# GpSimd's clearing behind the first norm, loads in order of use, and the split of maxima one maximum earlier

## The chip, the cores and the metric

The program runs on all 8 cores of one Trainium2 chip, four cores to a die. Sixteen sequences are divided among them, two for each core, and the cores do not talk to each other. The metric is the time in microseconds (us) of the slowest core for one execution; several executions give a median. TensorE is called PE in the profile, VectorE DVE, ScalarE ACT, GpSimd POOL, SyncE SP.

## The reference

One block of a transformer, for 16 sequences of 112 tokens of width 320 in 20 heads of 16, in fp32. LayerNorm, self attention and its output projection, LayerNorm, cross attention over 375 context tokens of width 192, LayerNorm, and a gated feed-forward network of inner width 1280, each with its residual:

```python
h1 = _ln(x, n1_g, n1_b)
x = _attn(h1, h1, q1, k1, v1, o1_w, o1_b, heads) + x
h2 = _ln(x, n2_g, n2_b)
x = _attn(h2, context, q2, k2, v2, o2_w, o2_b, heads) + x
h3 = _ln(x, n3_g, n3_b)
proj = h3 @ ff_w1 + ff_b1
a, g = jnp.split(proj, 2, axis=-1)
ff = a * jax.nn.gelu(g, approximate=False) @ ff_w2 + ff_b2
return ff + x
```

## The kernel before, in words

A core holds its two members (sequences) wholly in SBUF. The order of every engine's instructions is written out by hand, one stream for each engine; semaphores connect them. PSUM's eight banks are handed out by the table `USES`: each use has a name, a bank key and the names of the uses that must have been emptied before PE may write it. `psum.claim` on PE waits for these, `fill` and `empty` count. So the table decides which reader PE waits for, while it computes the same thing in the same order.

**The start.** SP issues the loads in a row: x of member 0, the identity, the weights of K and Q (`wkq_s`), then `wvo_s` (value weights in columns 0 to D, output weights behind them), `wkv_s` (the context's keys, their last 64 columns twice, and values), the context of both members, and `wqo_s`. DVE takes the statistics of the first norm (L828 to L832), POOL the power -0.5 (L1061), DVE scales into `z` (L836, and L840 for a copy of the last 64 columns), PE transposes (L284, the third transpose waits for the copy), and ACT (member 0) and DVE (member 1, L848) write `hT`, from which the projections of K and Q start (L313). Between these PE multiplies a tile of ones (L274), which nobody reads. POOL clears row 64 of four tiles after its second power (L1074, four memsets in a row): the last row of the biased third slice. These rows are first read by the product that makes the values of member 0, `v0` (L322), which waits for `zero_rows_set` and `wvo_loaded`. Member 0's context keys (`c00`, L330) wait for `ctx_loaded[0]` and `wkv_loaded`.

**Cross attention.** For each of ten groups `k` (five of each member, four heads each, each head in a 32-row quarter `r` of the PE), PE computes the scores once to find each query's maximum (`x{k}r{r}`, L393, one bank for each quarter, in the order 2, 3, 0, 1), DVE reduces each (L886), and PE computes the scores again in transposed form with the negated maximum added first (`s{k}a` and `s{k}b`: L405 adds the shift, L412 the scores). ACT takes exponentials (L749), and PE multiplies them with the values (`pc{k}`, L457). Maxima of two groups are turned together: DVE doubles them (L900), PE transposes (`tm1p`, L366), ACT rounds to bf16 (L739), and DVE writes the two-part `negmax` (L906, `split_negmax`), which empties the bank of `tm1p` and releases the shifts of groups 2p and 2p+1. `cross_scores(k, ahead)` lays maxima of a group `ahead` around the scores of `k`: quarters 2 and 3, the shift of `k`, some scores, quarters 0 and 1, the rest.

So for p = 2 the row of PE is: `cross_turn(2)`, `cross_values(2)`, then `cross_scores(4, 7)`, whose first instructions are `x7r2` and `x7r3` and the shift of group 4. DVE's row beside it is the four maxima of group 6, the split of `tm12`, and the four maxima of group 7. For p = 3 the same stands three numbers on: maxima of group 8, split of `tm13`, maxima of group 9. After `cross_scores(6, 9)` PE turns the heads of member 0 (`ta10`, `tb10`, L471).

Of the kernel before, what the change touches and what calls it, by code (L numbers as in the profile page):

```python
# [12 lines left out]
B, N, D = 16, 112, 320  # L13
PB = B // CORES
H, DH = 20, 16
CTX, J = 192, 375
# [15 lines left out]
TWICE = D + 64  # L32
# [110 lines left out]
def build(nc, x, ctx_t, wkq, wvo, wqo, wkv, w1, w2, o1_b, o2_b, b1, b2_rows, ln_cols, ident, out):  # L143
    with ExitStack() as top:
# [3 lines left out]
        def sem(name):  # L148
            return top.enter_context(nc.semaphore(name))
# [61 lines left out]
        z_doubled = sem("z_doubled")  # L211
# [9 lines left out]
        with nc.Block() as block:  # L221

            @block.sync
            def _(sp):
                def load_tiles(dst, src, rows, loaded):
                    sp.dma_start(dst[:, 0:rows // 128], src[0:rows // 128 * 128].rearrange("(k p) m -> p k m", p=128))\
                      .then_inc(loaded, 16)
                    sp.dma_start(dst[0:rows % 128, rows // 128], src[rows // 128 * 128:rows]).then_inc(loaded, 16)
# [17 lines left out]
                load_tiles(wvo_s, wvo, D, wvo_loaded)  # L246
                sp.dma_start(wvo_s[64:65, 2, D:2 * D], o1_b).then_inc(wvo_loaded, 16)
                load_wide(wkv_s, wkv, CTX, wkv_loaded)
                load_tiles(wkv_s[:, :, D:TWICE], wkv[:, 256:D], CTX, wkv_loaded)
                load_context(0)  # L250
                load_context(1)
# [18 lines left out]
            def _(pe):  # L270
# [282 lines left out]
                pe.wait_ge(wvo_loaded, 48)  # L553
# [4 lines left out]
                pe.wait_ge(wkv_loaded, 64)  # L558
# [7 lines left out]
                max_turn("tm00")  # L566
                context_values(0, 0)
# [20 lines left out]
                self_scores("sd1", 1, range(4))  # L588
                project_out(0, 0)
# [236 lines left out]
            def _(dve):  # L826
# [197 lines left out]
                for p in (2, 3):  # L1024
                    take_maxima_of(2 * p + 2)
                    split_negmax(f"tm1{p}")
                    take_maxima_of(2 * p + 3)
                    double_cross_maxima(p + 1)
# [29 lines left out]
            def _(pool):  # L1058
# [13 lines left out]
                pool.wait_ge(rstd_done, PB)  # L1072
# [52 lines left out]
```

## Time and profile before

| | |
|---|---|
| time, median of 3 | 128.93 us (128.83 to 129.24) |
| the profiled execution's own time | 128.54 us |
| its span on the slowest core (core 5) | 126.6 us |
| spans of the eight cores | 125.8 to 126.6 us |
| PE busy | 120.5 us, 95% |
| DVE busy | 60.6 us, 48% |
| ACT busy | 42.2 us, 33% |
| POOL busy | 8.2 us, 6% |
| PE clock granted | full in all 40 slices |
| moved from HBM | 9.91 MB |

The span runs from the first to the last instruction of a core; the time lies 1.94 us above it in this execution. The chain that ended last is made of PE work for 85% of the span, of DVE work for 7% and of a transfer for 3%.

### The profile page before, as it was taken

The numbers are of one execution on the slowest core, as the hardware profiler recorded it, in microseconds if no ns is written. First come the engines' busy times: TensorE is split into PE (matmuls) and PEld (weight loads), VectorE is DVE, ScalarE is ACT, GpSimd is POOL, SyncE is SP. The second block draws the span as 40 slices with busy tenths as digits, with TensorE's granted clock in tenths as the row PEclk, the third lists the DMA queues.
The fourth block names the chain that finished last, engine by engine and source line by source line (L and its number), as shares of the span: only waits on it lengthen the run. The fifth ranks groups of instructions, "written<-read, shape, count | busy, mean of one in ns | idle before, by whom it ended". The sixth has DMA issues, their size and how long they took to land.

```text
span 126.6 us, 3161 instructions; the slowest of 8 cores (125.8 to 126.6 us)
## 1 busy us (share of the span) xinstructions
PE 120.5 (95%) x1344; PEld 88.4 (70%) x1344; DVE 60.6 (48%) x166; ACT 42.2 (33%) x97; POOL 8.2 (6%) x19
## 2 busy tenths in 40 slices
PE   5979999999999999999999999999999999999990
PEld 1258565658476865678788787788887987878860
DVE  3574248404736519868597875460437220230111
ACT  4030441264243240437666756272311021111010
POOL 0291000000001000100000000030004000000000
PEclk9999999999999999999999999999999999999999
DMA  3999995000079998039700000000000000001001
GB/s 84 194 231 247 206 258 110 0 0 5 3 249 303 265 230 193 13 67 236 268 0 5 0 5 5 0 0 5 0 0 0 5 0 0 0 0 51 0 0 45
DMA packets 5631, 10.39 MB, mean 82 GB/s; under 512 B 1132, under 2 KB 4530, under 8 KB 5234
## 3 DMA queue, kind: packets, MB, share of 16 engines
q1 hardware_dynamic: 5346, 10.04, 32.0%
q8 instruction: 11, 0.18, 0.6%
q10 hardware_dynamic: 272, 0.15, 0.4%
q14 instruction: 2, 0.02, 0.0%
HBM read 9.91 MB, written 0.29 MB: 81 GB/s over the span
## 4 chain that ended last, share of the span: by engine, by line
PE 85%; DVE 7%; DMA 3%; issue 1%; ACT 1%; POOL 1%; DVEq 0%
PE ps L514 14%; PE ps L322 11%; PE ps L537 9%; PE ps L412 7%; PE ps L393 6%; PE ps L457 6%; PE ps L330 5%; PE ps L313 5%; PE ps L524 5%; PE ps L497 3%; DVE mx L886 3%; DMA x<-in_x 3%; PE ps L471 2%; PE ps L384 2%; PE ps L443 2%; PE ps L405 2%
## 5 line engine op out<-in xcount | busy, mean ns | idle before, releaser
L749 ACT ACTIVATE probs<-ps 125x672 f32<-125x672 f32 (+2 forms) x28 | 18.9, 702 | 17.1 <-PE ps L412 9.1
L886 DVE TENSOR_REDUCE mx<-ps 112x1 f32<-112x375 f32 x40 | 19.5, 541 | 5.5 <-PE ps L393 5.5
L514 PEld LDWEIGHTS ps<-hT,w_s 128*128 128x128 f32 x128 | 17.7, 192 | 1.5 <-issue 0.6
L514 PE MATMUL ps<-hT,w_s 128*128 128x112 f32 (+1 forms) x128 | 18.6, 296 | 0.0
L393 PE MATMUL ps<-k2T,q2T 32*112 32x375 f32 x80 | 15.3, 504 | 0.0
L412 PE MATMUL ps<-q2T,k2T 32*125 32x112 f32 x240 | 14.1, 272 | 0.0
L944 DVE SCALAR_TENSOR_TENSOR uT<-ps,b_s,gl 128x112 f32<-128x112 f32 (+1 forms) x16 | 5.1, 357 | 18.9 <-ACT gl L765 18.9
L765 ACT ACTIVATE gl<-ps,b_s 128x112 f32<-128x112 f32 (+1 forms) x16 | 5.2, 374 | 26.5 <-PE ps L524 26.5
L412 PEld LDWEIGHTS ps<-q2T,k2T 32*125 32x125 f32 x240 | 13.4, 183 | 0.0
L537 PE MATMUL ps<-w_s,uT 128*112 128x320 f32 x40 | 12.2, 444 | 0.0
L1061 POOL TENSOR_TENSOR rstd<-var_eps,neghalf 112x1 f32<-112x1 f32 x6 | 3.5, 576 | 88.5 <-DVE var_eps L832 88.5
L537 PEld LDWEIGHTS ps<-w_s,uT 128*112 128x112 f32 x40 | 6.6, 177 | 3.3 <-issue 0.3
L330 PE MATMUL ps<-ctxT,wkv_s 128*128 128x375 f32 (+1 forms) x24 | 8.6, 488 | 0.0
L457 PE MATMUL ps<-probs,v_s 125*17 125x112 f32 x240 | 7.7, 261 | 0.2
L322 PE MATMUL ps<-wkv_s,ctxT 128*125 128x320 f32 (+1 forms) x24 | 7.8, 445 | 0.1
L274 PE MATMUL ps<-warm 128*128 128x512 bf16 (+1 forms) x18 | 5.9, 491 | 1.5 <-DVE warm L966 1.5
L393 PEld LDWEIGHTS ps<-k2T,q2T 32*112 32x112 f32 x80 | 5.7, 171 | 1.8 <-issue 1.4
L405 PE MATMUL ps<-negmax,row_of 32*125 32x336 bf16 x40 | 6.6, 332 | 0.2 <-ACT probs L749 0.2
L457 PEld LDWEIGHTS ps<-probs,v_s 125*17 125x17 f32 x240 | 5.3, 97 | 1.9 <-issue 0.8
L524 PE MATMUL ps<-hT,w_s 64*128 64x112 f32 (+1 forms) x64 | 6.3, 314 | 0.0
L313 PE MATMUL ps<-hT,wkq_s 128*128 128x224 f32 (+3 forms) x36 | 6.0, 371 | 0.2 <-DVE hT L848 0.2
L330 PEld LDWEIGHTS ps<-ctxT,wkv_s 128*128 128x128 f32 (+1 forms) x24 | 4.2, 189 | 2.1
(90 smaller groups left out, 144.6 us busy)
## 6 DMA issues: line engine op xcount, KB each, us to landing
w_s<-in_w SPq DMA_DIRECT2D x1, 2560.0 KB, 14.6
w_s<-in_w SPq DMA_DIRECT2D x1, 1600.0 KB, 9.5
w_s<-in_w SPq DMA_DIRECT2D x2, 640.0 KB, 17.8
wkq_s<-in_wkq SPq DMA_DIRECT2D x2, 320.0 KB, 5.3
wvo_s<-in_wvo SPq DMA_DIRECT2D x1, 640.0 KB
wqo_s<-in_wqo SPq DMA_DIRECT2D x2, 320.0 KB
ctxT<-in_ctx_t SPq DMA_DIRECT2D x2, 187.5 KB, 7.8
wkq_s<-in_wkq SPq DMA_DIRECT2D x2, 160.0 KB, 6.7
```

The lines of the kernel that those rows point to most:

```text
L313: mm = pe.matmul(ps[p:p + m, psum.bank(use), 0:T], wkq_s[k, kt, c:c + m], hT[k, kt], start=kt == 0, stop=kt == KT - 1)
L322: mm = pe.matmul(ps[0:count, psum.bank(use), 0:D], xT[0:r, kt], w[0:r, kt, w0:w0 + D], start=kt == 0, stop=kt == len(rows) - 1)
L330: mm = pe.matmul(ps[:, psum.bank(use), 0:J], wkv_s[0:r, kt, 128 * m:128 * m + 128], ctxT[0:r, b, kt], start=kt == 0, stop=kt == 1)
L393: mm = pe.matmul(ps[0:N, psum.bank(use), 0:J], q2T[rows_of(r), b, g], k2T[rows_of(r), b, g // 2], start=True, stop=True)
L405: pe.matmul(ps[0:JW, r, 0:JT * N], row_of[rows_of(r), k % 2:k % 2 + 1].broadcast_to([RG, JW]), negmax[rows_of(r), TURNS.index(f"tm1{k // 2 ...
L412: mm = pe.matmul(ps[0:JW, r, jt * N:jt * N + N], k2T[rows_of(r), b, g // 2, jt * JW:jt * JW + JW], q2T[rows_of(r), b, g], start=False, sto ...
L457: mm = pe.matmul(ps[RG * r:RG * r + VW, psum.bank(use), 0:N], v2s[:, b, jt, c], probs[0:JW, slot, r, jt * N:jt * N + N], start=jt == 0, st ...
L514: pe.matmul(ps[:, psum.bank(use) + half, j * w:j * w + w], w1_s[:, kt, half * F + 128 * (2 * i + j):half * F + 128 * (2 * i + j) + 128], h ...
L524: mm = pe.matmul(ps[:, psum.bank(use) + half, j * w:j * w + w], w1_s[p, 2, half * F + 128 * (2 * i + j):half * F + 128 * (2 * i + j) + 128 ...
L537: mm = pe.matmul(ps[0:N, psum.bank(use), 0:D], uT[:, b, i, j * N:j * N + N], w2_s[:, 2 * i + j], start=first and j == 0, stop=last and j == 1)
L749: psum.empty(act.activation(probs[0:keys, slot_of(name), 2 * half:2 * half + 2, 0:width], ps[0:keys, 2 * half:2 * half + 2, 0:width], ACT. ...
L886: psum.empty(dve.tensor_reduce(mx[:, maxima_of(f"tm1{k // 2}"), r, k % 2:k % 2 + 1], ps[0:N, psum.bank(use), 0:J], AX.X, ALU.max), use)
```

## The change

There are four edits. The first three are at the start, the last in cross attention.

1. POOL clears the four rows when DVE has finished both copies (`z_doubled` of both members) and no longer when POOL's own second power is done.
2. The loads are reordered. The value half of `wvo_s` comes first, then the key half of `wkv_s` with its copy, the context of member 0, the value half of `wkv_s`, the context of member 1, and the output half of `wvo_s` with its bias row last. Halves that came in one transfer come in two.
3. Semaphores follow: `wv_loaded` for `v0`, `wk_loaded` for the context keys, `wkv_loaded` only ahead of the first context values, `wvo_loaded` only ahead of the first output projection.
4. In groups 6 and 8 the split stands ahead of the last of the four maxima (quarter 1). Beside it banks are exchanged: `x7r3` takes the bank of `tm12` and `x7r0` that of `x6r1`; `x8r2` then follows `x7r0` and `x8r3` follows `x7r3`. Likewise `x9r3` takes the bank of `tm13`, `x9r0` that of `x8r1`, `tb10` follows `x9r0` and `pc5` follows `x9r3`.

```diff
-    ("x7r2", "b6", "x6r0"), ("x7r3", "b7", "x6r1"), ("s4a", "Sa", "s3a"), ("s4b", "Sb", "s3b"), ("x7r0", "b4", "tm12"),
-    ("x7r1", "b5", "pc2"), ("pc3", "b6", "x7r2"), ("x8r2", "b7", "x7r3"), ("x8r3", "b4", "x7r0"), ("s5a", "Sa", "s4a"),
+    ("x7r2", "b6", "x6r0"), ("x7r3", "b4", "tm12"), ("s4a", "Sa", "s3a"), ("s4b", "Sb", "s3b"), ("x7r0", "b7", "x6r1"),
+    ("x7r1", "b5", "pc2"), ("pc3", "b6", "x7r2"), ("x8r2", "b7", "x7r0"), ("x8r3", "b4", "x7r3"), ("s5a", "Sa", "s4a"),
...
-    ("x9r2", "b5", "x8r0"), ("x9r3", "b6", "x8r1"), ("s6a", "Sa", "s5a"), ("s6b", "Sb", "s5b"), ("x9r0", "b7", "tm13"),
-    ("x9r1", "b4", "pc4"), ("ta10", "b5", "x9r2"), ("tb10", "b6", "x9r3"), ("pc5", "b7", "x9r0"), ("s7a", "Sa", "s6a"),
+    ("x9r2", "b5", "x8r0"), ("x9r3", "b7", "tm13"), ("s6a", "Sa", "s5a"), ("s6b", "Sb", "s5b"), ("x9r0", "b6", "x8r1"),
+    ("x9r1", "b4", "pc4"), ("ta10", "b5", "x9r2"), ("tb10", "b6", "x9r0"), ("pc5", "b7", "x9r3"), ("s7a", "Sa", "s6a"),
...
-                load_tiles(wvo_s, wvo, D, wvo_loaded)
+
+                load_tiles(wvo_s[:, :, 0:D], wvo[:, 0:D], D, wv_loaded)
+                load_tiles(wkv_s[:, :, 0:D], wkv[:, 0:D], CTX, wk_loaded)
+                load_tiles(wkv_s[:, :, D:TWICE], wkv[:, 256:D], CTX, wk_loaded)
+                load_context(0)
+                load_tiles(wkv_s[:, :, TWICE:TWICE + D], wkv[:, D:2 * D], CTX, wkv_loaded)
+                load_context(1)
+                load_tiles(wvo_s[:, :, D:2 * D], wvo[:, D:2 * D], D, wvo_loaded)
                 sp.dma_start(wvo_s[64:65, 2, D:2 * D], o1_b).then_inc(wvo_loaded, 16)
-                load_wide(wkv_s, wkv, CTX, wkv_loaded)
-                load_tiles(wkv_s[:, :, D:TWICE], wkv[:, 256:D], CTX, wkv_loaded)
-                load_context(0)
-                load_context(1)
...
-                pe.wait_ge(wvo_loaded, 48)
+                pe.wait_ge(wv_loaded, 32)
                 pe.wait_ge(zero_rows_set, 4)
                 tokens("v0", member(0), wvo_s, 0, BIASED, N)
                 self_maxima(0)
                 pe.wait_ge(ctx_loaded[0], 32)
-                pe.wait_ge(wkv_loaded, 64)
+                pe.wait_ge(wk_loaded, 64)
...
+                pe.wait_ge(wkv_loaded, 32)
                 context_values(0, 0)
...
+                pe.wait_ge(wvo_loaded, 48)
                 project_out(0, 0)
...
                 for p in (2, 3):
-                    take_maxima_of(2 * p + 2)
+                    for r in (2, 3, 0):
+                        take_cross_maxima(2 * p + 2, r)
                     split_negmax(f"tm1{p}")
+                    take_cross_maxima(2 * p + 2, 1)
                     take_maxima_of(2 * p + 3)
...
-                pool.wait_ge(rstd_done, PB)
+
+                pool.wait_ge(z_doubled, PB)
                 for i, row in enumerate((wvo_s[64:65, 2, 0:D], wkv_s[64:65, 1], ctxT[64:65, :, 1], wqo_s[64:65, 2, 0:TWICE])):
```

The row of SP before, from the value weights to the context of member 1 (`ctxT` is the context, two rows for each member):

```order
L226 DMA wvo_s<-in_wvo 128x2x640
L228 DMA wvo_s<-in_wvo 64x640
L247 DMA wvo_s<-in_o_b 1x320
L234 DMA wkv_s<-in_wkv 128x2x320
L234 DMA wkv_s<-in_wkv 64x2x320
L226 DMA wkv_s<-in_wkv 128x64
L228 DMA wkv_s<-in_wkv 64x64
L238 DMA ctxT<-in_ctx_t 128x375
L239 DMA ctxT<-in_ctx_t 64x375
L238 DMA ctxT<-in_ctx_t 128x375
L239 DMA ctxT<-in_ctx_t 64x375
```

The same stretch of SP's row in the changed kernel, as far as the context of member 1:

```order
L226 DMA wvo_s<-in_wvo 128x2x320
L228 DMA wvo_s<-in_wvo 64x320
L226 DMA wkv_s<-in_wkv 128x320
L228 DMA wkv_s<-in_wkv 64x320
L226 DMA wkv_s<-in_wkv 128x64
L228 DMA wkv_s<-in_wkv 64x64
L238 DMA ctxT<-in_ctx_t 128x375
L239 DMA ctxT<-in_ctx_t 64x375
L226 DMA wkv_s<-in_wkv 128x320
L228 DMA wkv_s<-in_wkv 64x320
L238 DMA ctxT<-in_ctx_t 128x375
L239 DMA ctxT<-in_ctx_t 64x375
```

The context of member 0 moves from eighth to seventh place, and what stands ahead of it holds half of `wvo_s` and half of `wkv_s` less. Four transfers are added in all.

The row of DVE before, from the doubling ahead of group 6 to the first maxima of group 7 (`b4` to `b7` are banks, the maxima of a group come in the order of quarters 2, 3, 0, 1, and `negmax` is the split of `tm12`):

```order
L900 COPY mx<-mx 112x4x2 [waits b7_emptied]
L886 TENSOR_REDUCE mx<-ps 112x1 [waits b4_filled]
L886 TENSOR_REDUCE mx<-ps 112x1 [waits b5_filled]
L886 TENSOR_REDUCE mx<-ps 112x1 [waits b6_filled]
L886 TENSOR_REDUCE mx<-ps 112x1 [waits b7_filled]
L906 SCALAR_TENSOR_TENSOR negmax<-rounded,masks,ps 128x112 [waits rounded_done]
L886 TENSOR_REDUCE mx<-ps 112x1 [waits b6_filled]
L886 TENSOR_REDUCE mx<-ps 112x1 [waits b7_filled]
L886 TENSOR_REDUCE mx<-ps 112x1 [waits b4_filled]
```

The same stretch of DVE's row in the changed kernel:

```order
L905 COPY mx<-mx 112x4x2 [waits b7_emptied]
L891 TENSOR_REDUCE mx<-ps 112x1 [waits b4_filled]
L891 TENSOR_REDUCE mx<-ps 112x1 [waits b5_filled]
L891 TENSOR_REDUCE mx<-ps 112x1 [waits b6_filled]
L911 SCALAR_TENSOR_TENSOR negmax<-rounded,masks,ps 128x112 [waits rounded_done]
L891 TENSOR_REDUCE mx<-ps 112x1 [waits b7_filled]
L891 TENSOR_REDUCE mx<-ps 112x1 [waits b6_filled]
L891 TENSOR_REDUCE mx<-ps 112x1 [waits b4_filled]
L891 TENSOR_REDUCE mx<-ps 112x1 [waits b7_filled]
```

The split has moved up by one maximum, and the second and third maxima of group 7 now lie in the banks `b4` and `b7` in this order. PE's row has the same products in the same order. Only the banks that it waits for are others; here it is from `x7r2` to the first shift, before:

```order
L393 MATMUL ps<-k2T,q2T 112x375 [waits b6_emptied]
L393 MATMUL ps<-k2T,q2T 112x375 [waits b7_emptied]
L405 MATMUL ps<-negmax,row_of 125x336 [waits b4_emptied,Sa_emptied]
L405 MATMUL ps<-negmax,row_of 125x336
L412 MATMUL ps<-q2T,k2T 125x112 x4
```

and in the changed kernel:

```order
L396 MATMUL ps<-k2T,q2T 112x375 [waits b6_emptied]
L396 MATMUL ps<-k2T,q2T 112x375 [waits b4_emptied]
L408 MATMUL ps<-negmax,row_of 125x336 [waits b4_emptied,Sa_emptied]
L408 MATMUL ps<-negmax,row_of 125x336
L415 MATMUL ps<-q2T,k2T 125x112 x4
```

The second product's wait is now for the bank that the split empties, which is the bank that the shift behind it waits for as well.

## Rows read from the trace of the kernel before

**Rows 1.** Windows of core 5: busy us (x) of PE, PEld, DVE, ACT, POOL; PEclk, DMA share, GB/s.

```profile
15.00:20.00 5.00, 5.00 (x49) 3.17 (x46) 2.50 (x4) 2.82 (x8) 0.00 (x0) 1.00 1.09 244
110.00:120.00 10.00, 10.00 (x79) 8.38 (x78) 1.64 (x5) 1.20 (x4) 0.00 (x0) 1.00 0.06 16
```

**Rows 2.** Timeline of core 5, start: start us, us, engine, line, [idle before <-releaser].

```profile
6.00 0.45 DVE L836 TENSOR_SCALAR z<-x,mv,rstd 112x320 f32<-112x320 f32 x1
6.36 0.31 DVE L840 TENSOR_SCALAR z<-x,mv,rstd 112x64 f32<-112x64 f32 x1
6.89 0.56 DVE L836 TENSOR_SCALAR z<-x,mv,rstd 112x320 f32<-112x320 f32 x1 [0.22 <-POOL rstd L1061]
6.92 0.36 POOL L1074 MEMSET wvo_s<- 1x320 f32 x1
...
7.33 0.80 POOL L1074 MEMSET wkv_s<- 1x768 f32 x1
7.38 0.80 DVE L840 TENSOR_SCALAR z<-x,mv,rstd 112x64 f32<-112x64 f32 x1
...
7.56 0.25 PEld L284 LDWEIGHTS ps<-eye,z 112*128 112x128 f32 x2
...
8.19 0.72 POOL L1074 MEMSET ctxT<- 1x750 f32 x1
...
8.24 0.32 PE L284 MATMUL ps<-eye,z 112*128 112x112 f32 x1 [0.22 <-DVE z L840]
...
8.67 1.00 DVE L848 TENSOR_SCALAR hT<-ps,lnc 128x112 f32<-128x112 f32 x3 [0.49 <-PE ps L284]
...
9.21 6.00 PE L313 MATMUL ps<-hT,wkq_s 128*128 128x224 f32 x36 [0.22 <-DVE hT L848]
...
17.93 2.79 PE L330 MATMUL ps<-ctxT,wkv_s 128*128 128x375 f32 x8
```

**Rows 3.** Core 5, the tile ctxT, its issue at 9.0 us and its landing.

```profile
L239 SPq DMA_DIRECT2D ctxT<-in_ctx_t x1: 770/770/770, 9.0 to 9.0; - x1
...
DMA to landing us min/median/max: 8.7/8.7/8.7
```

**Rows 4.** Timeline of core 3, first product with the context.

```profile
17.72 1.53 PE L330 MATMUL ps<-ctxT,wkv_s 128*128 128x375 f32 x4 [0.29 <-DMA ctxT<-in_ctx_t]
```

**Rows 5.** Timeline of core 5, PE, cross_scores(2, 5).

```profile
62.42 0.57 PE L393 MATMUL ps<-k2T,q2T 32*112 32x375 f32 x2
62.46 0.35 PE L405 MATMUL ps<-negmax,row_of 32*125 32x336 bf16 x2
```

**Rows 6.** Timeline of core 5, PE, from cross_scores(4, 7) to ta10 and tb10.

```profile
67.21 0.88 PE L393 MATMUL ps<-k2T,q2T 32*112 32x375 f32 x3
67.66 0.35 PE L405 MATMUL ps<-negmax,row_of 32*125 32x336 bf16 x2
...
69.92 0.57 PE L393 MATMUL ps<-k2T,q2T 32*112 32x375 f32 x2
...
72.68 0.88 PE L393 MATMUL ps<-k2T,q2T 32*112 32x375 f32 x3
73.13 0.35 PE L405 MATMUL ps<-negmax,row_of 32*125 32x336 bf16 x2
...
74.69 0.76 PE L471 MATMUL ps<-eye,ot 128*112 128x128 f32 x5
```

**Rows 7.** Timeline of core 5, DVE, groups 6 and 7.

```profile
65.37 1.91 DVE L886 TENSOR_REDUCE mx<-ps 112x1 f32<-112x375 f32 x4
67.19 0.32 DVE L906 SCALAR_TENSOR_TENSOR negmax<-rounded,masks,ps 128x112 bf16<-128x112 bf16 x1
68.13 1.00 DVE L886 TENSOR_REDUCE mx<-ps 112x1 f32<-112x375 f32 x2 [0.61 <-PE ps L393]
69.29 1.00 DVE L886 TENSOR_REDUCE mx<-ps 112x1 f32<-112x375 f32 x2 [0.16 <-PE ps L393]
```

**Rows 8.** Timeline of core 5, ACT, the rounding of tm12.

```profile
66.51 0.27 ACT L739 ACTIVATE rounded<-ps 128x112 bf16<-128x112 f32 x1
```

More of the change, by code:

```diff
@@ L210, in build @@
             "stats_done", "aggr_done", "var_done", "rstd_done", "z_done"))
-        z_doubled = sem("z_doubled")
+        z_doubled, wv_loaded, wk_loaded = sem("z_doubled"), sem("wv_loaded"), sem("wk_loaded")
         doubled, rounded_done = sem("doubled"), sem("rounded_done")
```

## The prediction

> **What bounds the kernel now.** I read the windows first, a table of busy time by stretch. The reader is to see there that PE is busy for 5.00 of 5 us and 10.00 of 10 us, at full granted clock, while DVE has 2.50 and 1.64 us in the same stretches [rows 1]. The order of PE's work does not change, and no product is added or removed. So only two things can move the time: how early PE starts its real work, and how long it stands inside the chain for somebody else. I looked for both in the timeline, at the start and in cross attention, since a busy figure with modelled ends hides short stands.
>
> At the start the chain goes over DVE: the scaled z of member 1, its doubled columns, the third transpose at 8.24, the columns of hT at 8.67, and the first projection at 9.21, each of which names the one before as what it waited for [rows 2]. From 9.21 on PE runs its 6.00 us of projections and goes on without a stand to the context keys at 17.93, where no idle time is noted [rows 2].
>
> **Edit 1, POOL's clearing.** The doubled columns of z (L840, 64 columns) took 0.31 us for member 0 and 0.80 us for member 1, the same instruction on the same shape. What differs is its neighbour: a memset of POOL runs from 7.33 to 8.13, and L840 of member 1 ends at 8.18, just behind it [rows 2]. The scaling ahead of it (L836) took 0.56 us against 0.45 us for member 0, and a memset of 0.36 us began beside it at 6.92 [rows 2]. With POOL's clearing moved behind both, L836 should give back 0.11 and L840 0.49 us, 0.60 together.
>
> The Trainium skill, page "SBUF — State Buffer", section "Who interferes with whom", has it that GpSimd and a 2-port VectorE instruction share one pair of ports, and that whoever starts first keeps it for the whole instruction. By that rule L836, which began ahead of the memset, would lose nothing and the gain would be L840's alone, 0.49; L840's row agrees with the rule, while L836's 0.56 us is more than it would make.
>
> PE can use nearly all of the 0.60. The two transposes ahead have their weight loads at 7.56 for 0.25 us [rows 2]; they follow L836, so they come at about 7.45 and end at 7.70, when the doubled columns are ready (8.18 - 0.60 = 7.58, and 0.06 for the signal, as from 8.18 to 8.24). So the third transpose moves from 8.24 to about 7.70: 0.54 us. The columns of hT and the projections follow at their present distances (0.43 and 0.54 us), which makes 8.67 the start of L313. I take **0.55 us**; bounds 0.35 (L836 gives nothing and PE adds a tenth) and 0.60.
>
> What is moved beside other work: the four memsets, three of them 0.36, 0.80 and 0.72 us [rows 2] and the fourth taken at no more than 0.80, so at most 2.7 us from about 7.65 on, to 10.4. DVE's hT columns run beside them from 8.1. The trace has that case: they took 1.00 us for three, with the memset of ctxT under way from 8.19 to 8.91 as they began at 8.67 [rows 2]; I cost it at nothing, and at most at the 0.49 us that such a neighbour cost L840. The cleared rows are wanted by v0, behind the projections, at 8.67 + 6.00 = 14.7, so there are 4 us of cover.
>
> **Edits 2 and 3, the loads.** The context of member 0 is issued at 9.04 (second part) and lands 8.7 us later, at 17.7 [rows 3]. On core 5 PE wants it at 17.93, so only 0.2 us of the 0.55 would get past it. On core 3 it already is the last to come: L330 at 17.72 had stood 0.29 us for it [rows 4]. The new order takes out of its way the output half of wvo (400 KB) and the value half of wkv (240 KB). At the 244 GB/s of that stretch [rows 1] this is 640/244 = 2.6 us, so it lands at about 15.1 against a wish for 17.4. The four further issues, at most 0.77 us each by the row of 770 ns [rows 3], stand behind it: ahead of it there are six where there were seven. The moved halves are wanted later: the context values behind the 2.79 us of keys [rows 2], the output half after the first attention. Worth nothing by itself, these edits decide whether the 0.55 arrives. Without them it would be 0.2. If smaller pieces halve the rate, 2.27 MB instead of 2.91 MB ahead of and with the context still come no later than today, and the term is 0.2 again. I keep 0.2 to 0.6 as its range.
>
> The Trainium skill, page "DMA: Bandwidth & Descriptors", section "Anatomy of one DMA — SWDGE (gpsimd) path", fits a transfer as 2.0 us and its bytes at 436 GB/s. By that rate the 640 KB would be an estimated 1.5 us, and the context at 16.2; the measured 244 GB/s is what I use, and either is ahead of 17.4.
>
> **Edit 4, the split and the banks.** The undisturbed form is in cross_scores(2, 5): first maxima product at 62.42, first shift at 62.46, 0.04 us behind [rows 5]. In cross_scores(4, 7) it is 67.21 and 67.66, and in cross_scores(6, 9) 72.68 and 73.13: 0.45 us behind, both times [rows 6]. The shift waits for the split, which runs on DVE from 67.19 to 67.51, behind four maxima from 65.37 [rows 7]. One maximum is 1.91/4 = 0.48 us. With the split ahead of the fourth, DVE could begin at 66.7; the rounded copy on ACT ends at 66.78 [rows 8], so it is 66.82 to 67.14, and the shift can go at 67.29, 0.15 behind as now. That is 0.37 us earlier. The fourth maximum then ends at about 67.6; its bank is wanted by x7r0, some 0.85 us behind x7r2, at 68.1.
>
> But what is gained there has to get past DVE again. The maxima of group 7 begin when x7r2 is done, at 68.13 as before, since x7r2 itself doesn't move. They take two times 1.00 us less overlap, and the 0.16 us for which DVE stood ahead of the second pair [rows 7] is all that can fall away: third maximum 69.09 to 69.60. x8r2 now needs the bank of x7r0, so it comes at 69.60 + 0.15 = 69.75 instead of 69.92 [rows 6]: 0.17 us. The remaining 0.2 us turn into a stand for a bank. From there the pattern repeats 5.47 us later (67.21 to 72.68). x9r2 comes at 72.51, its shift at 72.57 rather than 73.13: 0.54 us ahead. The maxima of group 9 begin at 73.42, their third ends at 74.86, and tb10, which now follows x9r0, can't start before 75.0. ta10 and tb10 end today at 74.69 + 0.76 = 75.45 [rows 6]; then it is 75.1. So **0.35 us** come out of edit 4. Bounds: 0.37 + 0.54 = 0.91 if the bank waits cost nothing, and below nothing, -0.2, if the split wins nothing and the exchanged banks (x8r2 and tb10 after a third maximum instead of a second) still bite.
>
> **Behind it.** From 76 us on everything that DVE and ACT do for PE is released by this chain, and PE runs dense to the end [rows 1]. So I let both terms through whole: 0.55 + 0.35 = 0.90 us. Against the profiled execution's own time, 128.54, this is 127.64. The median of the three runs lies 0.39 above that execution, at 128.93, so the forecast is 128.93 - 0.90 = 128.03, rounded to 128.0.
>
> **The rivals.**
> - Both terms arrive in full, without bank stands: 0.60 + 0.91 = 1.5 at most, about 1.3 likely, 127.6. For it speaks that the 0.45 us stand twice. Against it speaks DVE, which has one maximum every 0.48 us and gets x7r2 no earlier.
> - Only the start counts, and the exchanged banks give back what the split wins: 0.55, so 128.4. For it speaks that DVE's row of maxima from 65.37 on is dense and the 0.16 us are its only stand there.
> - Only cross attention counts, or the start gives 0.2: the loads in smaller pieces bring the context as late as today. That gives 0.35 to 0.55 in all, 128.5 as its middle. For it speaks rows 4; against it 2.6 us of bytes.
> - Slower. The split holds DVE's row while it waits for ACT. The rounded copy is done at 66.78 [rows 8] when the third maximum ends at 66.80, so there is no slack. Let ACT be late by d behind the third maximum. Then the fourth ends at 66.80 + d + 0.32 + 0.48, and x7r0, which now needs its bank 0.15 later, at 67.75 + d, is wanted at 68.1: from d = 0.35 on PE stands for it, where before it had the bank of tm12. With d = 1.0 this is 0.65 in each of the two groups, 1.3 us; less the 0.55 of the start it is 0.75 slower, 129.7. It passes zero from d = 0.63 on. Against it: in the trace the copy is there before the third maximum is.
> - The change doesn't do what it says at the start, since another neighbour of L840 (POOL's power ahead) is what slows it. Against it: member 0's L840 ran beside that power with 0.31 us. This is in the third rival's price.
>
> **How the numbers follow.** Forecast case 0.50, its own range 127.8 to 128.3; both in full 0.12; start only 0.18; 128.5 case 0.12; slower 0.08. A measurement of this kernel can tell about 0.3%, 0.39 us, from no change: faster is below 128.54, slower above 129.32. The first three cases lie on the faster side, nearly all of them, and so does a part of the fourth: 0.77. No change gets 0.16, slower 0.07. The range of 8 in 10 takes the forecast, both neighbours and the fourth case: 127.5 to 128.7.
>
> **What would show it.** Right: L840 of member 1 at about 0.31 us and L836 at 0.45, POOL's first memset behind them; the gap from statistics to L313 shorter by 0.55; no idle time for ctxT on any core; 0.04 to 0.1 us between x7r2 and its shift, and between x9r2 and its shift; x8r2 0.17 us nearer to x7r2; PE ahead of tb10 waiting for a maximum. Wrong: hT's columns longer than 1.00 us for three, L330 or v0 waiting for a transfer, L906 of tm12 waiting for ACT by more than 0.2, or a new wait behind 76 us that takes the gain back. The start also depends on when x lands, which is not mine to forecast, so distances count and not times from zero.

## The result, and the profile after

The changed kernel took 127.60 us, the median of its runs, against 129.09 us for the kernel before beside it. The ratio is 0.988, with a 95% interval of 0.984 to 0.992. One of the four executions, with a lower granted clock on one die, is left out of the ratio. Two later comparisons, each on one chip with its own runs of before, gave 0.989 (0.985 to 0.993) and 0.991 (0.988 to 0.994), medians 127.64 against 128.80 and 127.67 against 128.69. So the gain is 1.0 to 1.5 us by the medians, where 0.9 was forecast.

The page of the changed kernel, its first lines:

```profile
span 125.8 us, 3166 instructions; the slowest of 8 cores (124.8 to 125.8 us)
## 1 busy us (share of the span) xinstructions
PE 119.7 (95%) x1344; PEld 87.8 (70%) x1344; DVE 59.9 (48%) x166; ACT 42.1 (33%) x97; POOL 8.2 (6%) x19
```

The shares are those of before. The profiled execution took 127.71 us, 0.83 less than the one of before, and its slowest core is now core 4.

The timeline of core 4 at the start, which answers [rows 2] (start us, us, engine, line; L841, L845, L853, L316 and L333 are the former L836, L840, L848, L313 and L330):

```profile
4.46 0.49 DVE L833 BATCH_NORM_STATS2 stats<-x 112x6 f32<-112x320 f32 x1 [2.39 <-DMA x<-in_x]
...
6.98 0.45 DVE L841 TENSOR_SCALAR z<-x,mv,rstd 112x320 f32<-112x320 f32 x1 [0.22 <-POOL rstd L1068]
...
7.34 0.30 DVE L845 TENSOR_SCALAR z<-x,mv,rstd 112x64 f32<-112x64 f32 x1
...
7.71 0.36 POOL L1082 MEMSET wvo_s<- 1x320 f32 x1 [0.76 <-DVE z L845]
...
8.12 0.73 POOL L1082 MEMSET wkv_s<- 1x768 f32 x1
8.16 1.00 DVE L853 TENSOR_SCALAR hT<-ps,lnc 128x112 f32<-128x112 f32 x3 [0.51 <-PE ps L287]
...
8.70 6.00 PE L316 MATMUL ps<-hT,wkq_s 128*128 128x224 f32 x36 [0.22 <-DVE hT L853]
...
17.42 2.79 PE L333 MATMUL ps<-ctxT,wkv_s 128*128 128x375 f32 x8
```

Member 1's scaling takes 0.45 us instead of 0.56, its doubled columns 0.30 instead of 0.80, and POOL begins behind them. The columns of hT, now beside two memsets, still take 1.00 us for three. From the first statistics to the projections there are 4.24 us; before there were 4.84 on the slowest core (4.37 to 9.21). That is 0.60 us. The context products follow the projections at 8.72 us, the distance of before. Only half of the eight cores have the whole 0.60: in the kernel before the distance is 4.84 to 4.86 us on every core, in this trace 4.23 or 4.24 on four and 4.38 to 4.75 on the other four.

The timeline of PE on core 4 in cross attention, which answers [rows 6]:

```profile
66.76 0.57 PE L396 MATMUL ps<-k2T,q2T 32*112 32x375 f32 x2
66.84 0.35 PE L408 MATMUL ps<-negmax,row_of 32*125 32x336 bf16 x2
...
69.19 0.57 PE L396 MATMUL ps<-k2T,q2T 32*112 32x375 f32 x2
...
71.95 0.57 PE L396 MATMUL ps<-k2T,q2T 32*112 32x375 f32 x2
72.00 0.35 PE L408 MATMUL ps<-negmax,row_of 32*125 32x336 bf16 x2
...
73.56 0.64 PE L474 MATMUL ps<-eye,ot 128*112 128x128 f32 x4
74.38 0.32 PE L474 MATMUL ps<-eye,ot 128*112 128x128 f32 x1 [0.18 <-DVE mx L891]
74.63 0.77 PE L460 MATMUL ps<-probs,v_s 125*17 125x112 f32 x24
```

The reader sees the shift 0.08 and 0.05 us behind the first product of maxima, where it stood 0.45 us behind twice. x8r2 comes 2.43 us after x7r2 instead of 2.71, x9r2 5.19 instead of 5.47. At 74.38 there is the new stand: tb10 waited 0.18 us for a maximum. From x7r2 to `pc5` it is 7.87 us. Before it was 8.25: from 67.21 [rows 6] to this line of core 5, which [rows 6] does not show:

```profile
75.46 0.77 PE L457 MATMUL ps<-probs,v_s 125*17 125x112 f32 x24
```

That is 0.38 us.

The timeline of DVE on the same core, which answers [rows 7], has the split between the third and the fourth maximum:

```profile
64.91 1.45 DVE L891 TENSOR_REDUCE mx<-ps 112x1 f32<-112x375 f32 x3
66.35 0.33 DVE L911 SCALAR_TENSOR_TENSOR negmax<-rounded,masks,ps 128x112 bf16<-128x112 bf16 x1
66.60 0.54 DVE L891 TENSOR_REDUCE mx<-ps 112x1 f32<-112x375 f32 x1
67.67 1.91 DVE L891 TENSOR_REDUCE mx<-ps 112x1 f32<-112x375 f32 x4 [0.54 <-PE ps L396]
```

Four maxima of group 7 now run in one row of 1.91 us, and the 0.16 us stand in their middle is gone.

So these two stretches show 0.60 + 0.38 = 0.98 us, a little more than the forecast's sum. The span of the slowest core fell by less, from 126.6 to 125.8 us: its x landed 0.09 us later, and from the context products to the end all eight cores won about 0.3 us (108.3 to 108.4 us after 108.6 to 108.7), not 0.38. The medians show more than 0.98 in each of three comparisons, and the traces of the slowest cores alone cannot say why. The experiments ask which edit brings what.

All times below are medians beside runs of before made together with them. There are three sets: the first (clearing_only, loads_only, split_and_banks_only, after_again) has 128.80 us for before, the second (clearing_and_loads, split_old_banks, banks_no_split, banks_next) 128.87, the third (the other four) 128.69. A ratio is to the kernel before of the same set, with its 95% interval. Context to end is the time from the first product with the context to the last instruction of a core.

### The profile page after: what moved, and what is told of

The parts are those of the page before. It is cut to its first block, busy times and chain, and to the rows that moved or that the text cites. A ratio compares the mean times of both kernels' runs of the same rounds, so it can differ in the third digit from the quotient of the medians.

```text
span 125.8 us, 3166 instructions; the slowest of 8 cores (124.8 to 125.8 us)
## 1 busy us (share of the span) xinstructions
PE 119.7 (95%) x1344; PEld 87.8 (70%) x1344; DVE 59.9 (48%) x166; ACT 42.1 (33%) x97; POOL 8.2 (6%) x19
## 4 chain that ended last, share of the span: by engine, by line
PE 85%; DVE 8%; DMA 3%; issue 1%; ACT 1%; DVEq 0%
PE ps L517 14%; PE ps L325 12%; PE ps L540 9%; PE ps L415 6%; PE ps L460 6%; PE ps L333 5%; PE ps L396 5%; PE ps L316 5%; PE ps L527 5%; DVE mx L891 4%; PE ps L500 3%; DMA x<-in_x 3%; PE ps L387 2%; PE ps L446 2%; PE ps L474 2%; PE ps L287 2%
## 5 line engine op out<-in xcount | busy, mean ns | idle before, releaser
L333 PE MATMUL ps<-ctxT,wkv_s 128*128 128x375 f32 (+1 forms) x24 | 8.6, 488 | 0.0
L316 PE MATMUL ps<-hT,wkq_s 128*128 128x224 f32 (+3 forms) x36 | 6.0, 371 | 0.2 <-DVE hT L853 0.2
L333 PEld LDWEIGHTS ps<-ctxT,wkv_s 128*128 128x128 f32 (+1 forms) x24 | 4.2, 190 | 2.1
```

What stands on the lines that cost most here:

```text
L316: mm = pe.matmul(ps[p:p + m, psum.bank(use), 0:T], wkq_s[k, kt, c:c + m], hT[k, kt], start=kt == 0, stop=kt == KT - 1)
L333: mm = pe.matmul(ps[:, psum.bank(use), 0:J], wkv_s[0:r, kt, 128 * m:128 * m + 128], ctxT[0:r, b, kt], start=kt == 0, stop=kt == 1)
```

## One edit at a time

**clearing_only.** The kernel before with this alone:

```diff
-                pool.wait_ge(rstd_done, PB)
+                pool.wait_ge(z_doubled, PB)
```

> The kernel before with POOL's clearing behind both doubled columns, and nothing else. Theory A (the terms of the prediction add, the loads only decide what gets past them): from the first statistics to the first projection 4.24 us instead of 4.85 on a core where x lands late, but the context products then stand for the context, by 0.2 to 0.6 us, so that the whole is 0.1 to 0.3 us faster than before. Theory B (the context is early enough on the core that counts): no stand at the context products and 0.6 us faster.

Measured: 128.84 us, ratio 0.999 (0.996 to 1.002). By itself the clearing brings nothing that can be told; the interval reaches from 0.5 us faster to 0.2 us slower. The start is quicker than before, as in the changed kernel: from the statistics to the projections the eight cores have 4.22 to 4.55 us, and core 2, below, has 4.33 (3.93 to 8.26). But then PE meets the transfers. The timeline of PE on core 2, the slowest of this execution:

```profile
8.26 6.00 PE L313 MATMUL ps<-hT,wkq_s 128*128 128x224 f32 x36 [0.22 <-DVE hT L848]
14.19 1.87 PE L322 MATMUL ps<-wvo_s,hT 128*112 128x320 f32 x6
16.00 1.05 PE L347 MATMUL ps<-k1T,q1T 32*112 32x112 f32 x32
17.74 1.53 PE L330 MATMUL ps<-ctxT,wkv_s 128*128 128x375 f32 x4 [0.69 <-DMA ctxT<-in_ctx_t]
```

PE was through with the self maxima and stood 0.69 us for the context. Six of the eight cores did, for 0.34 to 0.80 us. There was another stand, at v0, which waits for `wvo_loaded`; the profile names the bias row of `wvo_s`. Cores 0, 1 and 3 stood there for 0.19 to 0.28 us, and core 4 for 0.73:

```profile
14.54 1.87 PE L322 MATMUL ps<-wvo_s,hT 128*112 128x320 f32 x6 [0.73 <-DMA wvo_s<-in_o_b]
```

Theory A has its mechanism: the transfers hold back what the clearing wins. How much of its 0.1 to 0.3 us is left can't be told from these runs. The expectation of theory B, no stand, is refuted.

**loads_only.** The kernel before with edits 2 and 3, that is the whole hunk of the loads and the waits for `wv_loaded`, `wk_loaded`, `wkv_loaded` and `wvo_loaded` shown above, with POOL's wait, table and maxima as before.

> The kernel before with the new order and semaphores of the loads (edits 2 and 3), and nothing else. Theory A: no core stands for the context any more, but the core whose x lands last sets the time and did not stand for it before; 0 to 0.2 us faster. Theory B (the whole change was 1.49 us faster in its medians where its traces show 0.92; the rest comes from the loads): 0.4 to 0.6 us faster.

Measured: 128.36 us, ratio 0.996 (0.994 to 0.998), 0.44 us faster. No core stands for the context or the weights in its trace; every core has 5.93 or 5.94 us from projections to v0 and 0.98 or 0.99 from the maxima to the context. This is theory B's number, and the forecast had put these edits at nothing. Why they pay is in the next run. The new order also has a small price. From the context products to x7r2 every core takes 49.32 to 49.53 us with the whole new order, and 49.27 to 49.31 without it. Beside a core of wvo_halves_only, below, the rows agree as far as the first values of the context, where PE has the new wait for `wkv_loaded`, and are 0.06 us later from there on. No idle time is noted at that wait, and why it costs this is open.

**split_and_banks_only.** The kernel before with edit 4, the table and the order of maxima, and nothing else.

> The kernel before with edit 4 alone, split one maximum earlier and banks exchanged. Theory A: from x7r2 to pc5 7.87 us instead of 8.25, and 0.38 us faster as a whole. Rival: the gain is given back behind it, where the last group's products wait for DVE or ACT; under 0.15 us.

Measured: 128.37 us, ratio 0.996 (0.993 to 0.999), 0.43 us faster, as theory A expected. From the context products to the end every core has 108.2 to 108.3 us, where the kernel before has 108.6 to 108.7 on all eight. This kernel has the loads of before. The timeline of PE on core 0, the slowest of its eight (span 126.3 us):

```profile
8.35 6.00 PE L313 MATMUL ps<-hT,wkq_s 128*128 128x224 f32 x36 [0.22 <-DVE hT L848]
14.81 1.87 PE L322 MATMUL ps<-wvo_s,hT 128*112 128x320 f32 x6 [0.45 <-DMA wvo_s<-in_o_b]
16.61 1.05 PE L347 MATMUL ps<-k1T,q1T 32*112 32x112 f32 x32
17.98 1.22 PE L330 MATMUL ps<-ctxT,wkv_s 128*128 128x375 f32 x3 [0.31 <-DMA ctxT<-in_ctx_t]
```

This is the row that the forecast lacked. The first stand is at v0, the second at the context. On this core x came early (first statistics at 3.51 us), and yet it ended last, since it stood 0.45 us at v0 and 0.31 us at the context. With the old order of loads the slowest core is not always the one whose x comes late; in some executions it is one whose weights or context come late. The time is the largest of eight, so a second cause of lateness costs in the median even if it does not show on the slowest core of one trace. The spans of all executions of this set agree: in before the median core took 126.2 us and the slowest of eight 126.8, in loads_only 126.0 and 126.4. The late end of the eight moved most. A rival, that x lands earlier with the new order, has the traces against it: x is issued ahead of all that was moved, and the latest first statistics of a core stand at 3.96 to 4.37 us in the three traces with the old order and at 4.02 to 4.50 in the ten with the new one.

**after_again** and **after_third** are the changed kernel, unedited, in the first and in the third set.

> The changed kernel once more, to be compared with its parts on one chip. Theory A: 0.9 to 1.0 us faster than before (0.60 + 0.38 and nearly nothing from the loads), and the 1.49 us of its first medians are chance of x's landing. Theory B: 1.4 us or more faster again, so that a part of the gain stands in neither of the two terms.

> The changed kernel, beside its next step on one chip. Every theory: 1.1 to 1.5 us faster than before, context products to the end 108.3 us.

Measured: 127.64 and 127.67 us, 1.16 and 1.02 us faster. So 1.49 was on the high side, as theory A had it, and 0.9 to 1.0 was too low, as theory B had it; B's own 1.4 or more was not reached either. The parts alone add to 0.04 lost, 0.44 and 0.43 won, 0.83 together; the whole gives 1.16 in the same set. That the clearing pays only together with the loads is what the stands in the traces show. The medians point the same way, but their intervals are too wide to show a difference of 0.3 us.

**clearing_and_loads.** The changed kernel with the table and the maxima of before, so edits 1 to 3 alone (the four table lines, taken back, are left out here):

```diff
-                    for r in (2, 3, 0):
-                        take_cross_maxima(2 * p + 2, r)
+                    take_maxima_of(2 * p + 2)
                     split_negmax(f"tm1{p}")
-                    take_cross_maxima(2 * p + 2, 1)
                     take_maxima_of(2 * p + 3)
```

> The changed kernel without edit 4: clearing and loads, maxima and banks as before. Theory B (the loads have a value of their own, since before the change the slowest core is often one whose value weights or context are late, and clearing alone runs into the same transfers): no stand for a transfer on any core, context to end 108.67 us as before, 1.0 us faster than before, which is more than clearing alone (0.15) and loads alone (0.54) together. Theory A (terms simply add): 0.7 us.

Measured: 128.05 us, ratio 0.993 (0.991 to 0.996), 0.82 us faster; context to end 108.7 to 108.9 us on all cores and no stand for a transfer. Clearing and loads apart give 0.40, together 0.82. That is theory B's direction, but less than its 1.0; the interval, 0.6 to 1.2 us, holds both theories. Not all cores gain 0.60. On three cores where x comes early (statistics at 3.45 to 3.63 us), the distance from statistics to projections is not 4.22 but 4.7 to 5.0 us. The timeline of core 5 (statistics at 3.45 us) shows who holds it, first PE:

```profile
3.17 2.98 PE L277 MATMUL ps<-warm 128*128 128x512 bf16 x7
5.95 0.76 PE L287 MATMUL ps<-eye,z 112*128 112x112 f32 x3
6.50 0.84 PE L277 MATMUL ps<-warm 128*128 128x256 bf16 x3
7.14 0.62 PE L287 MATMUL ps<-eye,z 112*128 112x112 f32 x3
7.60 0.60 PE L277 MATMUL ps<-warm 128*128 128x256 bf16 x4
8.42 0.62 PE L316 MATMUL ps<-hT,wkq_s 128*128 128x224 f32 x2 [0.22 <-DVE hT L853]
```

and then DVE's columns of hT, which wait for PE and for nobody else:

```profile
6.34 0.31 DVE L845 TENSOR_SCALAR z<-x,mv,rstd 112x64 f32<-112x64 f32 x1
...
7.88 1.00 DVE L853 TENSOR_SCALAR hT<-ps,lnc 128x112 f32<-128x112 f32 x3 [1.23 <-PE ps L287]
```

The doubled columns were ready at 6.65, and PE was still busy with the tile of ones and with its transposes until 7.76. This core ended at 126.0, a tenth of a microsecond ahead of the slowest one. Here lies a part of the rest of the clearing's 0.60.

An early x alone does not make it. Core 0 of the same trace has its statistics at 3.63 us and a distance of 4.26, and there the three products on the tile of ones, 0.84 us above, took 0.49:

```profile
6.45 0.49 PE L277 MATMUL ps<-warm 128*128 128x256 bf16 x3
```

So it is also how long PE takes for the same products. That can hold a core with a late x too: on core 6 of after_again, the slowest of its trace, with statistics at 4.28 us, the distance is 4.40. And there is a second brake, which core 3 of the changed kernel shows. Its columns of hT began 3.69 us behind the statistics, as on a quick core, but the projections came 0.76 us behind them and not 0.54:

```profile
7.54 1.00 DVE L853 TENSOR_SCALAR hT<-ps,lnc 128x112 f32<-128x112 f32 x3 [0.49 <-PE ps L287]
8.30 6.00 PE L316 MATMUL ps<-hT,wkq_s 128*128 128x224 f32 x36 [0.44 <-DVE hT L853]
```

The profile puts this wait down to hT. But the first tile of `wkq_s`, for which PE waits as well, was issued at 1.65 us and landed 6.5 us later, at 8.15, when the first columns had already been written; on core 5 of this trace, with the normal 0.54, it took 5.2 us.

**wvo_halves_only.** The kernel before, with only the value half of `wvo_s` first and the output half last; `wkv_s` is in wide transfers as before. As in the changed kernel, v0 waits for `wv_loaded` and the output projection for `wvo_loaded`; these lines are left out here:

```diff
-                load_tiles(wvo_s, wvo, D, wvo_loaded)
-                sp.dma_start(wvo_s[64:65, 2, D:2 * D], o1_b).then_inc(wvo_loaded, 16)
+                load_tiles(wvo_s[:, :, 0:D], wvo[:, 0:D], D, wv_loaded)
...
                 load_context(1)
+                load_tiles(wvo_s[:, :, D:2 * D], wvo[:, D:2 * D], D, wvo_loaded)
+                sp.dma_start(wvo_s[64:65, 2, D:2 * D], o1_b).then_inc(wvo_loaded, 16)
```

> The kernel before with the value half of wvo first and its output half and bias row behind both contexts; wkv in one wide transfer ahead of the context as before. Theory (what the loads are worth is the 400 KB taken out of the way of value weights and context, 1.6 us): no stand for a transfer on any core, 0.4 to 0.55 us faster than before, like the whole reordering. Rival (the context still comes late, as 240 KB of values stand ahead of it): stands at the context on some cores and 0.1 to 0.3 us.

Measured: 128.40 us, ratio 0.996 (0.995 to 0.998), 0.29 us faster, and no stand on any core: 5.93 to 5.94 and 0.98 to 0.99 us again. The theory is right about the stands; its 0.4 to 0.55 us was not reached in the median, but lies within the interval. The intervals of this run and of loads_only lie over each other. So with the old clearing the moved output half is enough to end every stand in the trace; how much the moved half of `wkv_s` adds is not told apart.

## The split and its banks

**split_old_banks.** The changed kernel with the table of banks of before, the split one maximum early. The edit is the four table lines of the change, taken back.

> The changed kernel with the split one maximum earlier but the table of banks as before. Theory: x7r3 still follows x6r1, whose maximum now comes behind the split, and PE takes its products in order, so the shift behind x7r3 stands as long as before or longer: 0.4 to 0.6 us from x7r2 to the shift, x7r2 to ta10 and pc5 8.2 to 8.4 us, 0.35 to 0.5 us slower than the changed kernel. Rival (the exchange is needless, the split alone gives it): 0.08 us to the shift and the time of the changed kernel.

Measured: 128.05 us, ratio 0.994 (0.991 to 0.996), the time of clearing_and_loads. The timeline of PE on core 4:

```profile
66.56 1.00 PE L396 MATMUL ps<-k2T,q2T 32*112 32x375 f32 x3
67.10 0.35 PE L408 MATMUL ps<-negmax,row_of 32*125 32x336 bf16 x2
...
74.16 0.76 PE L474 MATMUL ps<-eye,ot 128*112 128x128 f32 x5
74.92 0.67 PE L460 MATMUL ps<-probs,v_s 125*17 125x112 f32 x20
```

The split ended at 66.48 on DVE, yet the shift came at 67.10, 0.54 us behind x7r2. What stands between is x7r3, which waits for the bank of the fourth maximum, which now ends at 66.94. PE takes its products in the written order, so the early split wins nothing without the exchange. x7r2 to `pc5` is 8.36 us, as expected.

**banks_no_split.** The changed kernel with the exchanged banks, and the four maxima ahead of the split (the diff of clearing_and_loads, with the table left as in the changed kernel).

> The changed kernel with the exchanged banks but the split behind all four maxima. Theory: the split ends 0.5 us later, the shift stands 0.45 us as before, and x8r2 and tb10 wait for a third maximum in place of a second: x7r2 to pc5 8.25 to 8.5 us, 0.4 to 0.6 us slower than the changed kernel, and no faster than clearing and loads alone. Rival (it is the banks that pay): x7r2 to pc5 near 7.9 us.

Measured: 128.15 us, ratio 0.996 (0.993 to 0.998). Timeline of PE on core 4:

```profile
65.95 0.92 PE L396 MATMUL ps<-k2T,q2T 32*112 32x375 f32 x3
66.41 0.35 PE L408 MATMUL ps<-negmax,row_of 32*125 32x336 bf16 x2
...
73.46 1.00 PE L474 MATMUL ps<-eye,ot 128*112 128x128 f32 x5
74.39 0.77 PE L460 MATMUL ps<-probs,v_s 125*17 125x112 f32 x24
```

The shift is at 0.46 us again, and ta10 with tb10 take 0.93 us to `pc5` instead of 0.77. From x7r2 to `pc5` it is 8.44 us, 0.19 more than before, and from the context to the end 108.9 us on most cores instead of 108.7. This is the lower bound of -0.2 us that the forecast gave for edit 4. Neither half of the edit helps alone, and each alone costs 0.1 to 0.2 us from x7r2 to `pc5`; together they give 0.38. In the medians the two runs can't be told from clearing_and_loads.

**banks_next** and **banks_next_again.** What is left in the trace is the stand for the third maximum. So the banks are exchanged once more, such that what PE wants first waits for the maximum that ends first. Of each line of the table only the entries that differ stand here:

```diff
-("x8r2", "b7", "x7r0"), ("x8r3", "b4", "x7r3")
+("x8r2", "b4", "x7r3"), ("x8r3", "b7", "x7r0")
-("tm13", "b7", "x8r2"), ("pc4", "b4", "x8r3")
+("tm13", "b4", "x8r2"), ("pc4", "b7", "x8r3")
-("x9r3", "b7", "tm13")
+("x9r3", "b4", "tm13")
-("x9r1", "b4", "pc4"), ("ta10", "b5", "x9r2"), ("tb10", "b6", "x9r0"), ("pc5", "b7", "x9r3")
+("x9r1", "b7", "pc4"), ("ta10", "b5", "x9r2"), ("tb10", "b4", "x9r3"), ("pc5", "b6", "x9r0")
-("tm14", "b4", "x9r1"), ("pc6", "b6", "tb10"), ("o10", "b7", "pc5")
+("tm14", "b7", "x9r1"), ("pc6", "b6", "pc5"), ("o10", "b4", "tb10")
-("pc7", "b4", "tm14")
+("pc7", "b7", "tm14")
-("pc8", "b4", "pc7"), ("f00", "Fb", "pc6 o10")
+("pc8", "b4", "o10"), ("f00", "Fb", "pc6 pc7")
```

> The changed kernel with the banks exchanged once more so that what PE wants first waits for the maximum that ends first: x8r2 follows x7r3 and x8r3 follows x7r0, tb10 follows x9r3 and pc5 follows x9r0, and the uses behind them are moved to fit. Theory (the remaining stands are for the third maximum): x8r2 0.1 us earlier, the 0.18 us ahead of tb10 gone, x7r2 to pc5 7.6 to 7.7 us instead of 7.87, 0.15 to 0.25 us faster than the changed kernel. Rival (DVE's row is the bound there, the stand only moves to pc5): x7r2 to pc5 7.8 to 7.9 us, and the same time.

> The banks exchanged once more, again, beside the changed kernel. Theory: 108.05 us from the context products to the end as in its first trace, so 0.28 us faster than the changed kernel, 1.4 to 1.7 us faster than before. Rival (its traced gain is lost among the eight cores): the median within 0.1 us of the changed kernel's.

Measured: 127.47 us in the second set (ratio 0.990, 0.987 to 0.993) and 127.39 in the third (0.989, 0.986 to 0.991), where the changed kernel beside it had 127.67. Timeline of PE on core 4, first trace:

```profile
66.04 0.57 PE L396 MATMUL ps<-k2T,q2T 32*112 32x375 f32 x2
...
68.38 0.66 PE L396 MATMUL ps<-k2T,q2T 32*112 32x375 f32 x2
...
72.83 0.76 PE L474 MATMUL ps<-eye,ot 128*112 128x128 f32 x5
73.67 0.77 PE L460 MATMUL ps<-probs,v_s 125*17 125x112 f32 x24
```

x8r2 comes 2.34 us after x7r2 instead of 2.43, ta10 and tb10 take 0.76 us in one piece, and x7r2 to `pc5` is 7.63 us instead of 7.87. From the context to the end all cores have 108.0 to 108.1 us in both traces, where the changed kernel has 108.3 to 108.5. So it is 0.28 us faster than the changed kernel by the medians of the third set, whose two intervals overlap, and 0.2 to 0.4 by the traces, in which all sixteen cores are quicker. It has the lowest median of this study. The rival, that the stand only moves to `pc5`, is refuted.

**fewer_warm.** banks_next with one number changed:

```diff
-                keep_busy(10)
+                keep_busy(8)
```

> banks_next with 8 instead of 10 long products on the tile of ones ahead of the first transposes. Theory (they hold up only the cores whose x lands early, which do not set the time): on cores with x at 3.4 to 3.6 us the distance from the statistics to the projections falls from 4.6 to 5.0 us to 4.23, the slowest core and the median stay, within 0.1 us of banks_next. Rival 1 (early cores sometimes set the time too): 0.1 to 0.3 us faster. Rival 2 (PE idles longer ahead of the transposes and is granted its lower clock for a while): slower, with a granted clock below 1.0 between 5 and 9 us.

Measured: 128.48 us, ratio 0.995 (0.992 to 0.998), and the spread is its result: from 127.07 us, the quickest execution of the study, to 129.80. In nine of twelve executions between one and five cores needed 126.0 to 127.8 us, while the others stayed at 124.4 to 125.6. In the six executions of banks_next_again, the same kernel with ten, no core needed more than 125.6. The trace is of an execution in which no core was late, so it shows all eight at about 125:

```profile
core 0: 124.9 us, clock 0.998
...
core 3: 124.9 us, clock 0.997
...
core 7: 125.0 us, clock 1.000
```

Theory and rival 1 are refuted, since the median rose by 1.1 us over banks_next. Of rival 2 the direction came true, but its sign, a lower granted clock at 5 to 9 us, can't be read: no late core was traced, and the mean clock of the late ones is 0.987 to 1.000. What makes single cores 1 to 3 us late there stays open. Early cores got only a part of what was expected: statistics to projections 4.47 and 4.58 us on the two cores with x at about 3.5, the others 4.22 to 4.24.

## Why the prediction was right, and where it was not

- **DVE at the start.** Right on the traced slowest core. 0.60 us were expected of DVE from the neighbouring memsets, and 0.60 is what this core has. The doubled columns fell from 0.80 to 0.30, the scaling from 0.56 to 0.45 us. The second of these could not be expected from the rule of the Trainium skill, page "SBUF — State Buffer", section "Who interferes with whom": by it whoever starts first keeps the shared ports, and the scaling, which began ahead of the memset, would have lost nothing. The trace gives it 0.11 us back, and the measurement decides. The 0.55 that was taken was 0.05 too small there, and too large for four of the eight cores, which the forecast did not look at: they have 0.1 to 0.5 us, held by the tile of ones and its transposes or by the first tile of `wkq_s`.
- **Cover of the moved memsets.** Right. hT's columns took 1.00 us for three beside them, and v0 never waited for the cleared rows.
- **The context decides whether the gain arrives.** Right: without the loads six of eight cores stood for it, and the median did not move (clearing_only, 128.84 against 128.80); the forecast's 0.2 us lies within the interval of that run. The context now takes 6.3 us at most from its issue at 8.3 to its landing, so it is there at 14.6 where 15.1 was forecast.
- **"Worth nothing by itself, these edits decide whether the 0.55 arrives."** This step failed. The forecast put edits 2 and 3 at nothing, and loads_only gave 0.44 us. The step looked at one core of one execution, saw a start without idle time at 17.93 [rows 2], and took the stand of another core [rows 4] as a sign of how near it was and not as a cost of its own. It also asked only for the context, while v0 stood for the last row of `wvo_s`. The metric is the largest of eight, and in the old order a core with an early x and late weights can be that largest one.
- **The start term as a whole.** 0.55 was forecast; clearing and loads together measured 0.82 (0.6 to 1.2). That the missing 0.27 are the loads' own value, less what four of eight cores do not get of the clearing, is argued from the rows; no run divides it.
- **Edit 4.** Right in mechanism, and in size with some luck: 0.35 forecast, 0.38 in the trace, 0.43 alone in the medians. The shift came 0.08 us behind instead of 0.45. The stand for the third maximum turned up where it was forecast, at tb10, with 0.18 us; at x8r2 it was smaller, 0.28 us were won and not 0.17, because the empty bank reached PE sooner than the 0.15 us that I had allowed. tb10 likewise came 7.62 us behind x7r2 and not 7.79 as forecast (75.0 less 67.21), but it then held PE for 0.25 us up to `pc5` where the forecast had left 0.1; the two misses nearly cancel, 7.87 against 7.89. The lower bound, -0.2, is what banks_no_split measured. The upper bound, 0.37 + 0.54 = 0.91, was summed wrongly: the 0.54 already holds the 0.17 that the first group passes on, and by the prediction's own times it is 0.56. So the 1.5 us of the first rival was too high as well.
- **Slower through ACT.** It didn't happen: the split began at 66.35 on core 4, when the rounded copy that starts at 66.05 was there, right behind the third maximum.
- **The median.** 128.0 was forecast, and 127.6 to 127.7 measured. That is inside the range of 127.5 to 128.7, but at its quick end and outside the 127.8 to 128.3 of the forecast case. It is the number of the first rival, both terms in full without bank stands, and not its mechanism: the bank stands came as forecast, and the part that was missed is what the loads are worth over eight cores.

## What to carry to other kernels

A time that is the largest of eight cores has to be read on all eight: a wait that shows on any core, even one that does not end last in the trace, can be the cost in another execution; here removing such waits moved the median by 0.3 to 0.4 us. An instruction that runs for 0.31 us on one member and 0.80 on the next may have a neighbour, as here, so look at who starts and ends beside it before looking at its own operands. When an earlier result is to release a queue that is served in order, everything ahead of the released instruction must be released as early too; here the split and the banks each cost 0.1 to 0.2 us alone, and were worth 0.4 us together.

## What the runs showed of the hardware

- The same three products of 256 columns on the tile of ones took 0.84 us on core 5 of clearing_and_loads, at 6.50 us, and 0.49 us on core 1, at 6.62 us, in one execution and with a granted clock of 1.00 in the records of both. Whether PE had stood just before does not settle it: core 1 had stood 0.28 us, core 5 had not, but core 0 had not either and took 0.49 us. What does stays open.
- Two long products fewer ahead of the real work left the traced execution whole, but single cores were 1 to 3 us late in nine of twelve executions. In the six executions of banks_next_again, with ten, the slowest core lay between 125.1 and 125.6 us. Ten do not rule a late core out: one of the twelve executions of banks_no_split has one at 127.8.
- The start of the first statistics differs by about 1 us between the cores of one execution (3.40 to 4.37 us in the one before, 3.38 to 4.46 in the one after), by when x lands, and the slowest core of both traces is the one with the latest x. What lies behind the start differs little: context to end differs by less than 0.1 us over the eight cores of the kernel before.
